# Attention and a mixture-of-experts FFN on one core: the FFN stages fused, and expert rows moved by token lists

## The edit

The weights of gate, up and the shared down are scaled and split into fp16 parts during attention, with scales from sums of squares (ScalarE squares, TensorE sums, VectorE takes the value, GpSimd splits), in place of maxima on VectorE and a split in routing. The clears of the expert row buffer go. Routing and the whole shared expert become one block of 38 steps, which writes the normed rows to DRAM once and x2 plus the shared expert to the output, and puts token numbers into a list for each expert with small scatters, four tiles at a time. The down weights are split in that block too. The experts gather their rows by the list, make the down product as three fp16 products, and add their rows to the output with scatters that accumulate, each of which waits for the one before. The last stage goes.

```diff
+GROUP_CHUNKS = (DC, FC) + (DC,) * E
+W_RING = 6
+W_FROM, W_PER_BATCH = 5, 3
...
-            def clear_rows(t):
-                if t == 0:
-                    sp.wait_ge(zeros_ready, 1)
-                sp.dma_start(keep["rows_dram"].rearrange("(b r) d -> b r d", b=B)[t], zeros[:, :])\
-                    .then_inc(zeros_written, 16)
...
+            def convert(n):
+                whole, high, low = keep["weight_chunks"][n]
+                if n >= 2:
+                    pool.wait_ge(w_low_done, n - 1)
+                nc.gpsimd.tensor_scalar(w_staged[:, n % 2], whole, keep["w_scale"][:, W_GROUP[n]:W_GROUP[n] + 1],
+                                        None, ALU.mult).then_inc(w_stage_done, 1)
+                pool.wait_ge(w_stage_done, n + 1)
+                nc.gpsimd.tensor_copy(high, w_staged[:, n % 2]).then_inc(w_high_done, 1)
+                pool.wait_ge(w_high_done, n + 1)
+                nc.gpsimd.tensor_tensor(low, w_staged[:, n % 2], high, ALU.subtract).then_inc(w_low_done, 1)
+
...
+                for n in range(converted, min(converted + CONVERT_PER_BATCH, scaled)):
+                    convert(n)
+                    converted = n + 1
...
+            def weight_norm(g):
+                dve.wait_ge(w_summed, g + 1)
+                nc.vector.tensor_reduce(keep["w_norm"][:, g:g + 1], turn_ps[:, :], AX.X, ALU.max).then_inc(w_normed, 1)
...
+            def square_weight(n):
+                if n == 0:
+                    act.wait_ge(keep["weights_loaded"], keep["weights_count"])
+                if n >= W_RING:
+                    act.wait_ge(w_summed, W_GROUP[n - W_RING] + 1)
+                nc.scalar.activation(w_squares[:, n % W_RING], keep["weight_chunks"][n][0], ACT.Square)\
+                    .then_inc(w_squared, 1)
...
+            def sum_weight(g):
+                first = GROUP_END[g] - GROUP_CHUNKS[g]
+                pe.wait_ge(w_squared, GROUP_END[g])
+                pe.wait_ge(ones_ready, 1)
+                b = NORM_BATCH[g]
+                turn_free(min(b + 2, B), min(2 * b + 3, 2 * B), g)
+                for n in range(first, GROUP_END[g]):
+                    last = nc.tensor.matmul(turn_ps[:, :], ones_16[:, :], w_squares[:, n % W_RING],
+                                            start=(n == first), stop=(n == GROUP_END[g] - 1))
...
+            def list_tokens(g, half):
+                pool.wait_ge(slots_done, g + 1)
+                if g == 0 and half == 0:
+                    pool.wait_ge(blank_written, 32)
+                for r in range(2 * half, 2 * half + 2):
+                    for k in range(TOP):
+                        G.indirect_dma_start(
+                            out=entries,
+                            out_offset=bass.IndirectOffsetOnAxis(ap=slot[:, g, k, r:r + 1], axis=0),
+                            in_=entry[:, GROUP * g + r, k], in_offset=None).then_inc(entry_written, 16)
...
+            def load_list():
+
+                pool.wait_ge(rows_done, 1)
+                pool.wait_ge(entry_written, 16 * (2 * E + TOP * B))
+                for k in range(2):
+                    G.indirect_dma_start(
+                        out=listed[:, k].rearrange("i p c -> i (p c)"), out_offset=None, in_=list_dram,
+                        in_offset=bass.IndirectOffsetOnAxis(ap=row_u[0:TILES, k:k + 1], axis=0))\
+                        .then_inc(list_loaded, 16)
...
+            def place(g):
+
+                p = g % 2
+                dve.wait_ge(ranked, g + 1)
+                places = places_of(g).rearrange("p (t e) -> p t e", t=GROUP)
+                then(V.tensor_tensor(spot[:, :, :], places, region[:, :, :].broadcast_to([P, GROUP, E]), ALU.add))
+                for k in range(TOP):
+                    then(V.tensor_tensor(picked[:, k], chosen[:, p, k], spot[:, :, :], ALU.mult))
+                then(V.tensor_reduce(slot_f[:, :, :], picked[:, :], AX.X, ALU.add))
...
+            for s in range(B + LEAD + 1):
+                j = s - LEAD
+                if live(j - 1):
+                    low_hidden(j - 1)
+                if live(j - 2):
+                    accumulate(j - 2)
+                if live(s + 2):
+                    norm_stats(s + 2)
+                if live(s - 1):
+                    top(s - 1)
+                g, r = divmod(s - GROUP, GROUP)
+                if r == 1 and 0 <= g < GROUPS_T:
+                    place(g)
+                    if g == 0:
+                        pads()
+                if s == D_STEP + 1:
+                    down_norms()
+                if live(s):
+                    low(s)
+                if live(s + 2):
+                    norm_moments(s + 2)
+                if 0 <= g < GROUPS_T:
+                    if r == 0:
+                        choose(g)
+                        add_counts(g)
+                if live(j):
+                    hidden(j)
+                if s == B + 1:
+                    plan_tiles()
+                    plan_rows()
+                if s == B + 2:
+                    plan_values()
+                if s == B + 3:
+                    spread_values()
+            accumulate(B - 1)
+            plan_ids()
 
...
+            for s in range(B + LEAD + 1):
+                j = s - LEAD
+                if live(s):
+                    turn(s)
+                if live(j):
+                    gate_up(j)
+                if live(s):
+                    router(s)
+                if live(j - 1):
+                    down(j - 1)
+                if live(j):
+                    turn_hidden(j)
+                g, r = divmod(s - GROUP, GROUP)
+                if s == B:
+                    totals()
+                if s == D_STEP:
+                    down_sums()
+                if r == 0 and 0 <= g < GROUPS_T:
+                    rank(g)
+                if s == B + 1:
+                    tile_ends()
+                if s == B + 3:
+                    spread()
+            turn_list()
...
+        @block.gpsimd
+        def _(pool):
+            def gather(i):
+                if i >= RING:
+                    pool.wait_ge(turned, i - RING + 1)
+                nc.gpsimd.indirect_dma_start(
+                    out=x[:, i % RING], out_offset=None, in_=xg_dram,
+                    in_offset=bass.IndirectOffsetOnAxis(ap=keep["ids"][:, i:i + 1], axis=0))\
+                    .then_inc(x_loaded[i % RING], 16)
+
+            def add_y(i):
+
+                pool.wait_ge(y_done, i + 1)
+                if i >= 1:
+                    pool.wait_ge(y_added, 16 * i)
+                nc.gpsimd.indirect_dma_start(
+                    out=rows, out_offset=bass.IndirectOffsetOnAxis(ap=keep["ids"][:, i:i + 1], axis=0),
+                    in_=y[:, i % 3], in_offset=None, compute_op=ALU.add).then_inc(y_added, 16)
+
+            for i in range(RING - 1):
+                gather(i)
+            for i in range(N):
+                add_y(i)
+                if i + RING - 1 < N:
+                    gather(i + RING - 1)
+            pool.wait_ge(y_added, 16 * N)
...
+            def copy_y(t):
+                act.wait_ge(down_done, t + 1)
+                if t >= 3:
+                    act.wait_ge(y_added, 16 * (t - 2))
+                nc.scalar.activation(y[:, t % 3], down_ps[:, t % 2], ACT.Copy, scale=keep["y_scale"][:, t:t + 1])\
+                    .then_inc(y_done, 1)
...
+                for h_part, w_part in WHOLE:
+                    if h_part == 1:
+                        pe.wait_ge(hid_low, t + 1)
+                    for c in range(FC):
+                        start = e * (FC * 2 * D) + (c * 2 * D + w_part * D)
+                        last = nc.tensor.matmul(down_ps[:, t % 2], hid_t[:, t % 2, h_part, c],
+                                                keep["down_16"][:, bass.ds(start, D)],
+                                                start=(h_part + w_part + c == 0),
+                                                stop=(h_part == 1 and c == FC - 1))
...
-def combine(nc, x2_dram, acc_dram, y_dram, out, keep):
```

More of the change, by code:

```diff
@@ L64 @@
 TILES = T * TOP // P + E - 1
+EXPERTS = E + 1
+CHUNKS = EXPERTS * DC
+X_SCALE = 512.0
+WHOLE = ((0, 0), (0, 1), (1, 0))
+GROUP_CHUNKS = (DC, FC) + (DC,) * E
+GROUP_END = tuple(sum(GROUP_CHUNKS[:g + 1]) for g in range(len(GROUP_CHUNKS)))
+W_CHUNKS = GROUP_END[-1]
+W_GROUP = tuple(g for g, n in enumerate(GROUP_CHUNKS) for _ in range(n))
+W_RING = 6
+W_FROM, W_PER_BATCH = 5, 3
+NORM_BATCH = tuple(W_FROM + (end - 1) // W_PER_BATCH for end in GROUP_END)
+CHAIN_SETS = ((0, 2), (2, 6), (6, 10))
+CONVERT_PER_BATCH = 2
+NORM_TOP = 2.0 ** 14.5
+CHAIN_STEPS = 9
 def live(n, count=B):
@@ L429, in _ @@
                     residual(b - 2)
+                if chains and b > NORM_BATCH[chains[0][1][1] - 1]:
+                    number, (lo, hi) = chains.pop(0)
+                    scale_of(number, lo, hi)
+                    scaled = GROUP_END[hi - 1]
+                for n in range(converted, min(converted + CONVERT_PER_BATCH, scaled)):
```

(240 more changed lines are left out.)

1234 lines of the change are left out of this document (507 added, 727 removed).

## The computation

```python
# x (32, 128, 512), ctx (32, 128, 512); D = 512, I = 256, E = 8, K = 2
x = x + xcond(layernorm(x), ctx, ctx, length)   # 8 heads, softmax, 512 queries by 512 keys
# FFN on T = 4096 tokens
x = layernorm(x).reshape(-1, D)
shared = silu(x @ shared_gate_w) * (x @ shared_up_w) @ shared_down_w
logits = x @ router_w
top_val, top_idx = top_k(logits, K)
probs = zeros_like(logits).at[arange(T)[:, None], top_idx].set(sigmoid(top_val))
xin = probs.T[:, :, None] * x[None]
gate, up = split(einsum('etd,edf->etf', xin, gate_up_w), 2, axis=-1)
expert_out = einsum('eti,eid->etd', silu(gate) * up, down_w)
out = x_before_norm + shared + expert_out.sum(axis=0)
```

## Baseline

| What | Value |
|---|---|
| Time, median of 3 runs | 1466.97 us (1465.32 to 1468.22) |
| The profiled execution: its time, its span | 1466.01 us, 1464.3 us |
| Attention, 36 to 730 us: busy PE, DVE, ACT, POOL | 643.67, 640.00, 576.08, 374.32 of 694 us |
| Routing, 770 to 900 us: busy PE, granted clock | 108.65 of 130 us, 0.59 |
| Experts, 1030 to 1370 us: busy PE, granted clock | 330.74 of 340 us, 1.00 |
| Last stage, 1390 to 1464.3 us: busy PE, DMA share | 57.29 of 74.3 us, 0.92 |
| Row maxima in attention, 512 of them: busy, idle before | 604.8 us, 58.4 us (PE 53.7) |

### Profiler output for the unedited kernel

One profiled execution on the slowest core, in us unless ns is written; L12 is line 12 of the kernel. 1 busy time (PEld: TensorE's weight loads), 2 busy tenths in 40 slices (PEclk: granted clock), 3 DMA queues, 4 the chain that ended last, 5 costly groups with the idle time before them and its releaser, 6 DMA issues. The chain is left out here.

```text
span 1464.3 us, 28754 instructions
## 1 busy us (share of the span) xinstructions
PE 1273.1 (87%) x8991; PEld 544.6 (37%) x8992; DVE 1057.0 (72%) x1683; ACT 819.5 (56%) x1319; POOL 596.2 (41%) x824
## 2 busy tenths in 40 slices
PE   0888899999999999999927889867999999999795
PEld 0222222222222222222207864423555555555342
DVE  3987899999999999999728867662444444444487
ACT  0576888888888888888838873311222222222231
POOL 6454556655665565564135542770000000000476
PEclk9998999999999999999965559987999999999998
DMA  3387767666666666665446214652323333333698
GB/s 94 117 257 245 221 184 209 199 183 187 210 191 183 191 212 174 186 198 178 117 127 200 82 54 140 240 215 72 101 100 100 103 106 105 101 100 100 217 343 287
DMA packets 151393, 242.80 MB, mean 166 GB/s; under 512 B 30464, under 2 KB 64256, under 8 KB 151296
## 3 DMA queue, kind: packets, MB, share of 16 engines
q1 hardware_dynamic: 141056, 207.98, 45.8%
q0 software_dynamic: 10240, 33.56, 6.6%
HBM read 135.04 MB, written 105.91 MB: 165 GB/s over the span
## 5 line engine op out<-in xcount | busy, mean ns | idle before, releaser
L465 DVE TENSOR_REDUCE neg_max<-score_ps 128x2 f32<-128x1024 f32 x512 | 604.8, 1213 | 58.4 <-PE score_ps L633 53.7
L567 ACT ACTIVATE probs<-score_ps 128x1024 f32<-128x1024 f32 x512 | 521.2, 1025 | 109.3 <-PE score_ps L652 102.9
L671 PE MATMUL o_ps<-probs,v_t 128*32 128x256 f32 x4096 | 332.1, 396 | 16.0 <-ACT o_sb L574 14.4
L633 PE MATMUL score_ps<-stack 48*128 48x512 f16 x1024 | 204.6, 397 | 61.0 <-DMA stack<-split_dram 42.5
L1603 POOL DMA_INDIRECT c_y<-y_dram,place_all x64 | 66.6, 1041 | 402.5 <-POOLq L1370 383.3
L652 PE MATMUL score_ps<-stack 50*128 50x512 f16 x1024 | 202.4, 392 | 6.9 <-DMA stack<-nm_rows 5.1
L1511 PE MATMUL e_gu_ps<-gate_up,e_xt 128*128 x852 | 197.9, 382 | 5.6 <-issue 4.7
L1474 ACT ACTIVATE e_pause<-e_pause 1x1 f32<-1x1 f32 x71 | 14.4, 202 | 287.2 <-PE e_gu_ps L1511 287.2
L1424 DVE TENSOR_TENSOR e_hid<-e_gate,e_gu_ps 128x256 f32<-128x256 f32 x71 | 29.9, 421 | 171.0 <-ACT e_gate L1475 171.0
L671 PEld LDWEIGHTS o_ps<-probs,v_t 128*32 128x32 f32 x4096 | 82.7, 108 | 156.7 <-issue 148.2
L1532 PE MATMUL e_down_ps<-down,e_hid_t 128*128 x284 | 133.7, 593 | 1.0 <-DVE e_hid_t L1437 1.0
(11 more groups left out here) (179 smaller groups left out, 1658.5 us busy)
## 6 DMA issues: line engine op xcount, KB each, us to landing
stack<-split_dram SPq DMA_DIRECT2D x384, 64.0 KB, 2.3
rows_dram<-zeros SPq DMA_DIRECT2D x32, 568.0 KB, 4.8
e_x<-rows_dram SPq DMA_DIRECT2D x71, 256.0 KB, 2.7
y_dram<-e_y SPq DMA_DIRECT2D x71, 256.0 KB, 2.0
split_dram<-split_sb SPq DMA_DIRECT2D x64, 256.0 KB, 4.0
o_dram<-o_sb SPq DMA_DIRECT2D x128, 128.0 KB, 4.0
x_in<-in_x_dram SPq DMA_DIRECT2D x32, 256.0 KB, 3.6
ctx_sb<-in_ctx_dram SPq DMA_DIRECT2D x32, 256.0 KB, 4.1
```

The lines of the kernel that those rows point to most:

```text
L465: nc.vector.tensor_reduce(neg_max[:, t % 2, pair // 2, :, column_of:column_of + 1], score_ps[:, (2 * n) % SCORE_RING], AX.X, ALU.max, nega ...
L567: nc.scalar.activation(probs[:, n % PROBS_RING], score_ps[:, slot], ACT.Exp, scale=1.0 / SCORE_SCALE)\
L633: last = nc.tensor.matmul(score_ps[:, (2 * n) % SCORE_RING, half], stack[rows, t % 2, 0, pair, g * P:(g + 1) * P], stack[rows, t % 2, 1, p ...
L671: last = nc.tensor.matmul(o_ps[row:row + SLOT, cols], v_t[:, t % 2, g, 2 * pair + half, :], probs[:, n % PROBS_RING, half, q * L // 2:(q + ...
```

## Timing with the edit

The edit cost 2.1% of the run time.

The kernel became slower: 1499.47 us, median of 4 runs, against 1466.14 us, a ratio of 1.0213 with a 95% interval of 1.0161 to 1.0264, so the slowdown is clear of noise, but the interval reaches from under 2% to over it. One of the four runs, at 1516.24 us, was in a slow state at a lower granted clock, and the ratio leaves it out. The profiled execution took 1496.5 us, with a span of 1494.7 us.

What follows compares the result with a forecast made beforehand. Three blocks after attention stand in a row, the experts bound by TensorE. 1467 less 94 (end stage), 24 (experts) and 18 (attention), plus 10 (fused stage), gives 1341, taken as 1345 us; range 1300 to 1405.

Steps and rivals of the forecast that it cites:

- The removal of the last stage: After the experts, from 1370 to 1464.3 us: the gathering end stage goes, which saves 94 us.
- Three terms: Experts: 24 us saved; fused routing and shared-expert stage: 10 us lost; attention: 18 us saved, at most 40.
- TensorE's 4.9 us: Experts: with the down product in fp16, a tile falls from 5.38 to 4.9 us, saving 24 us in the stage.
- The rival that the prediction named: Experts: adding scatters wait for each other, 461 us; GpSimd's splits delay attention; end near 1490 us; slower given 0.04.
- 45 us for its ends: Fused stage: five leading steps, the start and the list at the end add some 45 us, making 237 against 227 us.
- gain 18 us: Attention: 32 clears leave the DMA queue and 36 row maxima leave VectorE; 18 us saved, at most 40.
- What the prediction named as a risk: Attention, within the rival: GpSimd's splits hold up attention's shifts by 1 us a batch.

## Looking back

### Why the prediction was wrong

The forecast was 1345 us, 1300 to 1405, and faster; the kernel took 1499.47 us against 1466.14 us. The removal of the last stage was right and gave its 94 us. Three terms failed, by 70 us in the experts, 54 us in the fused stage and 33 us in attention.

**The main cause is that each expert tile waits for the landing of the adding scatter before it.** The forecast gave a tile TensorE's 4.9 us and the wait nothing; for a scatter's landing it had only the 2.8 us of the plain scatters of the kernel before. That step failed: a scatter that adds landed after 4.9 us, and only then could the next go out, so that a tile took 5.72 us and the stage 427.8 us in place of 358 us. With the odd tiles' rows added into a second buffer, so that a scatter waits for the one two tiles back, the tile took 4.89 us, the stage 370.9 us and the kernel 1430.3 us, faster than the kernel before by 2.3%; but its output lacks the odd tiles, and what it costs to add the two buffers up was not measured. With the scatters made plain and the chain left as it was, landing fell to 2.7 us, the tile took 4.70 us and the stage 353.7 us; its output keeps the last row written and not the sum. TensorE's own work on a tile was thus forecast a little high, at 4.9 us. The rival that the prediction named, a wait that makes a tile 6.5 us, had the mechanism and too large a size. That its sum of 1490 us lies near the measured time is luck: its 461 us for the experts are 33 us too many, and it has nothing of what the fused stage lost.

The wait can't be dropped while all tiles add into one buffer: two tiles may hold the same token. The Trainium skill, DMA: Bandwidth & Descriptors, under Rules for kernel authors, says that an accumulating DMA reads its destination and writes it later, and that one must wait for the earlier DMA's semaphore. No run here took the wait away for rows that meet. The same page of the Trainium skill fits a transfer that GpSimd issues as 2.0 us plus its bytes at 436 GB/s (Anatomy of one DMA), which for 256 KB is an estimate of 2.6 us. The plain scatter's 2.7 us agrees, and the adding scatter's 4.9 us lies far off it.

**The fused stage was sized by TensorE, and what sets its pace is the token lists and GpSimd's queue.** The forecast took 237 us from TensorE's work and 45 us for its ends. The stage that now does routing and the shared expert took 290.9 us, 64 us more than routing and dispatch before, and 276.8 to 286.5 us in three other kernels that leave it unchanged. On GpSimd the three small operations of a tile's norm stand behind list scatters (1.27 us from one to the next) and splits of the down weights (3.4 us each). With the splits on VectorE the stage took 267.2 us; with the list scatters left out as well, 217.9 us. So about 49 us are the lists' and 10 to 24 us the split's, and TensorE's share was if anything overstated. How the 49 us divide between GpSimd's queue and slower loads was not separated. With the filler entries' scatters only spread over 16 steps, the stage stayed at 265.7 us. The scatters write 8 bytes a row, and with them a 256 KB load of x2 took 5.7 us to land, without them 3.1 us. The same page of the Trainium skill, under Specifications, says that a transfer below 512 bytes makes the DMA engine read, modify and write. The slower loads agree with it, but no run shows that step itself.

**Attention was expected to gain 18 us and lost 15 us.** The forecast took the transfers that clear the expert rows, and the row maxima of the weights, to lie on the path, as TensorE waited for the stack loads and VectorE was 92% busy. For the most part they did not: a steady batch took 20.87 us before and 20.87 us after, with and without them. TensorE's waits for the stack loads did fall, from 14.0 us in 14 waits to 5.7 us in 4, but by the trace the squares on ScalarE and the sums on TensorE took some 9 us back. No run put the clears back or took the squares and sums out, so these two shares are read from traces and not shown by an experiment. What the prediction named as a risk, GpSimd's splits holding up the shifts of the row maxima, came true in three batches, in which GpSimd worked out scales and then split two chunks of weights before it reached the row maxima of the next batch; TensorE waited 2.7 us in one of them and then ran for some microseconds at half its clock, so that these batches took 27.1, 25.7 and 26.2 us. With the splits put off in those batches alone, they took 21.8, 21.8 and 20.9 us, attention ended as early as in the kernel before, and the kernel took 1469.21 us. So 15 of the 33 us are the scales and splits in one batch, and the other 18 us the saving that did not come.

### What to carry to other kernels

When a change makes a transfer chain on itself, price the period of the chain (wait, issue, landing of that very kind of transfer) and set it beside the busiest engine; a landing read from a plain transfer does not price one that adds. Two destinations in turn can take a chain off the path without taking its waits away, if the two can be added up for less than the wait cost; no run here priced that. An engine at 50% busy is no free place for extra work when short operations that others wait for stand in the same queue: price what stands ahead of them.

### What the runs showed of the hardware

- A scatter of 128 rows of 2 KB that adds into DRAM took GpSimd 1.58 us to issue and landed after 4.9 us; the same scatter without adding took 0.98 us and landed after 2.7 us. The queue of these transfers held the 16 DMA engines for 14.3% of 1494.7 us against 8.4% of 1403.5 us, for the same bytes: (213.7 - 117.9) / 71 = 1.35 us more for each scatter. The queue holds the gathers and list scatters too, so some of that may be theirs.
- A wait of 2.7 us in a dense stretch was followed by a granted clock of 0.50, which is 1.2 GHz: the matmuls at 242 us took 0.61 us where they had taken 0.39 us, and the batch took 27.1 us in all, against 21.8 us with the wait taken away.
- Scatters of 8 bytes a row slowed other loads: 256 KB of x2 landed in 5.7 us beside them and in 3.1 us without them (medians of 32 loads, one run of each).
